# Attention chunks in another order, the first numerator ahead of the denominators, and tokens of phase 2 prepared sooner

## The edit

Three things. The order of the v and r chunks on TensorE goes from v0 r0 r1 v1 r2 v2 ... r7 v7 to v0 v1 r0 v2 r1 ... v7 r6 r7. On VectorE the product and the scan of chunk 0 stand ahead of the steps for the denominators. In phase 1 the transposes for phase 2 come after r tile 0 and v tile 0, with the normalizations, copies, scalings and mixes of phase 2 moved forward accordingly.

```diff
 def vr_fill():
-    order = ["v0", "r0"]
+    order = ["v0"]
     for j in range(1, 8):
-        order += [f"r{j}", f"v{j}"]
+        order += [f"v{j}", f"r{j - 1}"]
+    order.append("r7")
     return order
...
# TensorE, ffn_rest, after an r tile
-                    if p == 1 and t in (1, 2):
-                        transposes(2, 2 * t - 2)
-                        transposes(2, 2 * t - 1)
+                    if p == 1 and t == 0:
+                        transposes(2, 0)
+                        transposes(2, 1)
# and after a v tile
+                    if p == 1 and t == 0:
+                        transposes(2, 2)
+                        transposes(2, 3)
...
# VectorE, first_two
             for t in range(4):
                 gated_tile(1, t)
+                if t == 1 or t == 2:
+                    mix(2, 0, 4 * t - 4)
+                    mix(2, 0, 4 * t - 3)
                 residual(1, t)
-                if t == 2:
-                    for cc in range(4):
-                        mix(2, 0, cc)
+                if t == 1 or t == 2:
+                    mix(2, 0, 4 * t - 2)
+                    mix(2, 0, 4 * t - 1)
                 stats(3, t)
-            for cc in range(4, 8):
-                mix(2, 0, cc)
             for cc in range(4):
                 mix(2, 1, cc)
...
# VectorE, attn: the steps for the denominators become a function
-            (steps for the denominators, ahead of ekv(0))
+            def denominators():
+                cb = scar[s][:, 8:9]
+                v.tensor_copy(S[:, 0:1], cb)
+                v.tensor_tensor_scan(sy, ewb, D[:], cb, ALU.mult,
+                                     ALU.add).then_inc(vDs, 1)
+                if ai > 0:
+                    v.wait_ge(gQ, 8 * ai)
+                v.tensor_scalar(rden, D[:], eu, 2e-6, ALU.mult,
+                                ALU.max).then_inc(vDs, 1)
+                v.wait_ge(vDs, 3 * ai + 2)
+                v.tensor_copy(cb, S[:, BLK:BLK + 1])
+                v.tensor_add(rden, rden, sx).then_inc(vDs, 1)
             ekv(0)
             for j in range(8):
                 n = vbank(p, j)
-                if j > 0:
+                if j == 0:
+                    v.wait_ge(vE, 7 * (ai + 1))
+                    v.wait_ge(sDm, ai + 1)
+                else:
                     v.wait_ge(vNu, 8 * ai + j)
-                else:
+                if j == 1:
+                    denominators()
                     v.wait_ge(vDs, 3 * ai + 3)
...
# ScalarE, first_two: the new order
             for t in range(4):
                 tanh_tile(0, t)
-            tanh_tile(1, 0)
             norm(2, 0)
             norm(2, 1)
-            tanh_tile(1, 1)
+            tanh_tile(1, 0)
             column_before(2)
             evict_z(2, 0)
             norm(2, 2)
             evict_z(2, 1)
             norm(2, 3)
-            tanh_tile(1, 2)
             evict_z(2, 2)
             evict_z(2, 3)
+            tanh_tile(1, 1)
             for cc in range(4):
                 mu_z(2, 0, cc)
-            tanh_tile(1, 3)
+            tanh_tile(1, 2)
             for cc in range(4, 8):
                 mu_z(2, 0, cc)
+            tanh_tile(1, 3)
             for cc in range(8):
                 mu_z(2, 1, cc)
```

More of the change, by code:

```diff
@@ L687, in attn @@
                     mix(p, 1, 4 + j)
[L690 to L701, removed]
             def ekv(j):
```

## The computation

```python
def ffn(x):                                   # x, x_prev are layer-normed
    xr = mu_r * x + (1 - mu_r) * x_prev
    xk = mu_k * x + (1 - mu_k) * x_prev
    r = sigmoid(xr @ W_r)
    return r * (square(relu(xk @ W_k)) @ W_v)

def attn(x):
    k, v = mixed(x, mix_k) @ Wk.T, mixed(x, mix_v) @ Wv.T
    r = sigmoid(mixed(x, mix_r) @ Wr.T)
    # per head, over time; ew = exp(-exp(decay)), u = time_first
    #   num = sa + exp(u + k) * v
    #   den = sb + max(sum(exp(u + k)), 1e-6)
    #   sa = ew * sa + exp(k) * v;  sb = ew * sb + sum(exp(k))
    return (r * num / den) @ Wo.T
```

## Baseline

| | |
|---|---|
| time, median of 3 | 1163.86 us (1163.52 to 1164.29) |
| profiled execution | 1163.99 us; span 1162.5 us on its slowest core |
| TensorE matmul busy | 1123.5 us, 97% of the span |
| VectorE, ScalarE, GpSimd busy | 875.9, 716.9, 351.1 us |
| granted TensorE clock, mean of each core | 0.995 to 0.997 |
| TensorE waits at the first transposes (start of the run) | 14.5 us in 4 waits |
| TensorE waits for mixes, first two phases | 5.8 us in 2 waits |
| TensorE waits for mixes, phase 2 | 4.5 us in 1 wait |
| TensorE waits for the sums over k (L501) | 1.8 us in 4 waits |
| one mix on VectorE (L567), one scaling (L838) | 762 ns, 710 ns |
| one normalization by ScalarE (L774) | 1233 ns |
| one scan (L717) | 1281 ns |

### Profiler output for the unedited kernel

One profiled execution on the slowest core, in us unless ns is written; L12 is line 12 of the kernel. 1 busy time (PEld: TensorE's weight loads), 2 busy tenths in 40 slices (PEclk: granted clock), 3 DMA queues, 4 the chain that ended last, 5 costly groups with the idle time before them and its releaser, 6 DMA issues.

```text
span 1162.5 us, 18151 instructions; the slowest of 8 cores (1159.9 to 1162.5 us)
## 1 busy us (share of the span) xinstructions
PE 1123.5 (97%) x5128; PEld 511.4 (44%) x5232; DVE 875.9 (75%) x1388; ACT 716.9 (62%) x1080; POOL 351.1 (30%) x508
## 2 busy tenths in 40 slices
PE   3899899999999999999999999999999999999997
PEld 2444344444444444444444444444444444444443
DVE  5756889876667889886586788987756978898633
ACT  4826577784556467776456647777564655777821
POOL 3801474721011145540111116462001102646100
PEclk9999899999999999999999999999999999999999
DMA  9895410215331001112441202011434100101211
GB/s 210 126 168 82 73 37 1 38 37 163 109 91 37 2 19 19 23 33 73 127 156 26 37 1 37 2 37 37 136 100 128 28 10 1 37 1 38 55 55 73
DMA packets 106513, 71.56 MB, mean 62 GB/s; under 512 B 90928, under 2 KB 91056, under 8 KB 106416
## 3 DMA queue, kind: packets, MB, share of 16 engines
q1 hardware_dynamic: 98352, 55.71, 18.9%
q0 software_dynamic: 8064, 14.68, 8.4%
HBM read 46.26 MB, written 16.78 MB: 54 GB/s over the span
## 4 chain that ended last, share of the span: by engine, by line
PE 92%; DVE 3%; issue 2%; ACT 2%; DMA 1%; POOL 0%; SPq 0%; DVEq 0%; ACTq 0%; POOLq 0%
PE G L402 42%; PE G L415 19%; PE G L417 18%; PE G L472 4%; PE G L474 3%; PE G L437 2%; ACT X L838 1%; PE TD L472 1%; PE TD L474 1%; DVE X L567 1%; DVE S L684 1%; PE TD L501 1%; DMA R<-x 1%; PE TD L384 0%; ACT E L965 0%
## 5 line engine op out<-in xcount | busy, mean ns | idle before, releaser
L567 DVE SCALAR_TENSOR_TENSOR X<-zfm,small,X 128x512 bf16<-128x512 bf16 x448 | 323.8, 762 | 26.2 <-ACT X L838 26.2
L838 ACT ACTIVATE X<-zfm,sml_s 128x512 bf16<-128x512 bf16 x448 | 287.9, 710 | 1.9 <-PE G L402 1.7
L402 PE MATMUL G<-X,fwkt_s 128*128 128x512 bf16 x939 | 209.2, 379 | 1.1
L415 PE MATMUL G<-fwrt_s,X 128*128 128x512 bf16 x512 | 194.1, 379 | 1.2
L417 PE MATMUL G<-fwrt_s,X 128*128 128x512 bf16 x492 | 186.5, 379 | 0.0
L415 PE MATMUL G<-fwvt_s,E 128*128 128x512 bf16 x480 | 182.0, 379 | 0.9
L1030 POOL TENSOR_SCALAR small<-small 128x1 f32<-128x1 f32 x96 | 27.9, 290 | 501.4 <-DVE small L559 454.7
L417 PE MATMUL G<-fwvt_s,E 128*128 128x512 bf16 x462 | 175.1, 379 | 0.0
L589 DVE SCALAR_TENSOR_TENSOR E<-E,G 128x1024 f32<-128x1024 f32 x64 | 78.1, 1220 | 111.9 <-PE G L417 96.1
L879 ACT ACTIVATE E<-G 128x1024 f32<-128x1024 f32 x64 | 65.0, 1016 | 138.7 <-PE G L417 125.6
L774 ACT ACTIVATE ztm<-R,small 128x1024 bf16<-128x1024 f32 x96 | 117.7, 1233 | 47.3 <-POOL small L1036 46.1
(11 more groups left out here) (78 smaller groups left out, 1354.2 us busy)
## 6 DMA issues: line engine op xcount, KB each, us to landing
R<-x SPq DMA_DIRECT2D x32, 512.0 KB, 3.8
out<-R SPq DMA_DIRECT2D x32, 512.0 KB, 2.6
fwkt_s<-fwkt POOLq DMA_DIRECT2D x8, 256.0 KB, 10.8
fwrt_s<-fwrt POOLq DMA_DIRECT2D x8, 256.0 KB, 10.5
fwvt_s<-fwvt POOLq DMA_DIRECT2D x8, 256.0 KB, 19.4
wkt_s<-wkt POOLq DMA_DIRECT2D x8, 256.0 KB, 28.0
wvt_s<-wvt POOLq DMA_DIRECT2D x8, 256.0 KB, 36.8
wrt_s<-wrt POOLq DMA_DIRECT2D x8, 256.0 KB, 45.6
```

The lines of the kernel that those rows point to most:

```text
L402: last = t_.matmul(bank(f), w3[name][:, j, 128 * cc:128 * (cc + 1)], x[:, cc, :], start=cc == 0, stop=cc == 7)
L415: t_.matmul(bank(f), a, w3[name][:, cc, 0:512], start=cc == 0, stop=cc == 7)
L567: v.scalar_tensor_tensor(x, z3[seq_of(p)][:, cc, LEAD - 1:LEAD + BLK - 1], omu_ap(p, m, cc), x, ALU.mult, ALU.add).then_inc(vX, 1)
L838: s_.activation(xslot(p, m)[:, cc, :], z3[seq_of(p)][:, cc, LEAD:LEAD + BLK], AF.Identity, scale=mu_ap(p, m, cc)).then_inc(aM, 1)
```

## On the chip

The edit hardly moved the run time (+0.28%).

The changed kernel takes 1167.11 us (1166.66 to 1167.77, 9 runs) against 1163.64 us of the kernel before on the same chip: ratio 1.0028, 95% interval 1.0019 to 1.0037, some 3.3 us slower by the ratio. Times and ratios in this document leave out executions in which the cores of a die ran at a lower granted clock than the rest, as happens at times with either kernel.

The account below looks back on a forecast made before the run. TensorE was taken to bound the kernel, its matmuls filling 97% of the span, so only its waits can be won or added. Sum: 1163.9 + 4 (chunk order) - 0.7 (preparation of phase 2) = 1167.2 us, range 1162.0 to 1170.0.

Parts of the forecast that it names:

- The place of r6 costs half a microsecond in each attention phase: Output product of the 8 attention phases: r6 ends 3.45 us later, product 5 comes late, TensorE waits 0.5 us each: +4 us.
- gate 6 would start together with the output product: GpSimd at the end of phase 2's chunks: gate 6 starts at 165.5 us, the output product at 165.49.
- The earlier numerators save TensorE nothing: Attention phases: the earlier numerators lie on VectorE and GpSimd with slack, so TensorE gains nothing.
- The preparation of phase 2 wins 0.7 us: Start of phase 2: sooner transposes and mixes remove the 4.51 us wait, but most returns at the denominators' matmul: -0.7 us.
- the denominators' matmul start about 1 us sooner: Phase 2: 3.0 us of mixes lost by VectorE against a new wait of 1.5 us leaves 1 us or so.
- VectorE would lose four mixes: VectorE behind the last v tile of phase 1: four mixes of 0.76 us go, 3.0 us.
- the last tile of phase 1 would come 1.5 us later: Transposes for phase 2: ScalarE ends near 95.4 us, TensorE wants the last at 94.0, a new wait of 1.5 us.
- the last sum was held by VectorE rather than TensorE: Denominators' matmul of phase 2: its last sum over k, ended at 138.4 us, was held by VectorE, not TensorE.
- A longer wait ahead of the denominators' matmul may lower the clock: Phase 2: a wait of some 4 us ahead of that matmul may lower the clock again; counted within the -0.7 us.

## Review

### Why the prediction was right

The main cause: with the new order chunk r6 ends two chunks later on TensorE. GpSimd takes gate 6 (1 + tanh of r6, times the reciprocal of the denominators) ahead of product 5 (gate 5 times numerator 5), idles 0.96 us for r6, and the output product waits 0.53 us for product 5 in each of the eight attention phases, 4.2 us. With these two GpSimd operations exchanged so that product 5 comes first, and nothing else, the changed kernel took 1162.7 us (ratio to the kernel before 0.9991) instead of 1167.1 us (1.0028); with r6 put one chunk sooner on TensorE instead, it took 1162.6 us (0.9989).

- **The place of r6 costs half a microsecond in each attention phase, 4 us.** This was the prediction's main term, and it was right in mechanism and size. It forecast that gate 6 would start together with the output product, both at 165.5 us in the times of the old trace; in the new one they start at 164.44 and 164.39. The wait was put at 0.5 us and measured 0.53. The chunk order with the moved denominators alone made the kernel 1.0039 times as long, 4.5 us on the slowest core and 4.1 us on the mean of the cores; the difference from 4.2 us lies within the interval of 1.0024 to 1.0054. A single wait for a tanh, 0.4 to 0.8 us in one phase, is there on four of the eight cores of the changed kernel; what it costs was not tested.
- **The earlier numerators save TensorE nothing.** Right as far as these runs resolve it: the changed kernel without the wait for product 5 takes 1162.7 or 1162.6 us, and the sooner preparation of phase 2 with the attention untouched 1162.8 us. No worth of the order and the moved denominators shows beside the wait that they brought; the intervals of these ratios are some 1.2 us to either side.
- **The preparation of phase 2 wins 0.7 us.** Right in sign: alone it gave 0.9989, 1.3 us less, with an interval that reaches 1.0001, and 0.6 us less on the mean of the cores. But its terms were mis-sized, and the errors mostly cancel. The prediction let the denominators' matmul start about 1 us sooner, since VectorE would lose four mixes, 3.0 us, and the last tile of phase 1 would come 1.5 us later. On the cores read (4 before, 2 after, the slowest of each execution) it started 3.05 us sooner: 135.87 instead of 138.65 us, and another 0.27 us because the transposes of phase 0 lie that much later in the second trace (33.08 and 32.81 us). VectorE's stretch from the last statistics of phase 1 to the last sum over k fell from 18.31 to 14.14 us. Of these 4.17 us, the four mixes are 2.92 us, and 1.25 us are idle time that went: before, VectorE waited three times for the exponential of a k chunk, in a stage that TensorE had begun with the wait for mixes; after, it is never idle. That the last sum was held by VectorE rather than TensorE, so that only the mixes could be won, was the step that failed; even the row cited for it shows VectorE idle for 0.37 us. The last tile came only 1.1 us later, not 1.5 us: the new wait at the transposes is listed with 0.95 us.
- **A longer wait ahead of the denominators' matmul may lower the clock.** Right, and under-priced, in a sum that left well under 1 us for it: TensorE waited 3.44 us there, and from that matmul to the output product it then took 28.52 us instead of 26.84, 1.68 us lost at a mean clock of 0.94. With the preparation alone and the old chunk order the same stretch took 28.52 us too, so the loss is not that of the order.
- **What is left of the preparation differs from core to core.** Won 3.05, lost 1.68: 1.37 us stay in this pair of cores. That this is so near the 1.3 us of the preparation alone is in part chance. The k stage of phase 2, from its first matmul to the denominators' matmul, took 22.56 to 23.30 us on the eight cores of the profiled execution before, the longest on core 4, which is read here; after, it took 19.1 us on all eight. So the slowest core has more to win than the mean of the cores, which gained 0.6 us.
- **The sum.** 1167.2 us was forecast and 1167.11 measured. Such closeness is partly luck: the main term is 0.2 to 0.5 us too small, the other up to 0.6 us too small with opposite sign, and that other one rests on terms whose errors cancel.

### What to carry to other kernels

Before you move a chunk on the engine that sets the time, go through the queue of every engine behind it, operation by operation, and look for one that waits for the moved chunk while a ready operation that is wanted sooner stands behind it. Here exchanging two operations in GpSimd's queue took the changed kernel from 1.0028 to 0.9991 of the kernel before, some 4.3 us. And a wait that is removed in front of the engine that sets the time can come back at the next place where it needs a slower one: the 4.5 us wait for mixes became one of 3.4 us for the sums, with a lowered clock behind it, as there had been behind the old one (granted clock 0.50 from 120.89 to 125.00 us).

### What the runs showed of the hardware

- **TensorE's clock after a wait.** Behind the wait of 3.44 us ahead of the denominators' matmul of phase 2 the weight loads of chunk v1 follow each other every 0.43 us, against 0.2155 us in the chunk after it, half the pace: the granted clock was at the lower of its two levels, 1.2 GHz, and came back to 2.4 GHz with the next chunk. The granted clock was 0.50 from 137.5 to 139.9 us and 1.00 from 139.9 to 142.0 us. The Trainium skill, "TensorE: Matmul & The Clock Gate", Part 1, has these two levels, half rate for an idle array and the full rate for a busy one; the trace agrees, 0.43 against 0.2155 us. The price is paid behind the wait, and it is not fixed by the wait's length: in the profiled executions of the four kernels with the sooner preparation the stretch from the denominators' matmul to the output product, 26.84 us before, took 28.3 to 28.5 us on 28 of 32 cores and 29.8 us on the other four, 1.4 to 1.7 us lost against 3.0; the wait was 3.43 to 3.44 us on all 32. What decides between the two was not tested. Behind the wait of 0.95 us at the transposes (95.5 to 103 us) and behind that of 0.53 us in the output product (167 to 175 us) the clock was 1.00 (core 2 of the changed kernel).
- **GpSimd keeps its order.** It idled for 0.96 us ahead of gate 6, from 163.48 to 164.44 us, while both inputs of product 5, next in its queue, were ready from 162.26 us on. The Trainium skill, "Perfetto Trace Analysis", Tensor Engine Instruction, says that ScalarE, VectorE and GpSimd take their queues strictly in order; the trace agrees, and the exchange of the two operations shows what it costs here.
